# Dense build of a graph kernel: packed step counts, loads behind the products, closing products, one-hots a unit ahead

## The chip, the cores and the metric

One core of a Trainium2 chip runs the whole program in one launch. The metric is the device time of one execution in microseconds; the kernel before takes 6730.56 us (median of three runs, 6724.13 to 6734.07).

## The reference

Four graph layers in a row on 6250 nodes with 64 features and 200,000 edges (`src`, `dst`, `edge_weight`, `edge_attr`), each followed by a residual and a layer norm:

```python
x = _layernorm(x + _L0_gnn_ref(...))   # Chebyshev: three times  segment_sum((h * norm)[src], dst) * norm
x = _layernorm(x + _L1_gnn_ref(...))   # relu([x[src], x[dst], edge_attr, u] @ W1) summed by dst, then an MLP
x = _layernorm(x + _L2_gnn_ref(...))   # twice  segment_sum(edge_weight * h[src], dst), with hyperbolic norms
x = _layernorm(x + _L3_gnn_ref(...))   # segment_sum of (h @ W)[src] * norm, normalised over the nodes
```

Edges are sorted by `dst`, and `dst` is drawn as 6250 times the square of a uniform number: low nodes have very many edges, high nodes few. Rather than gather rows for each of the sums, the kernel first builds two dense 6250 x 6250 matrices from the edges: how many edges lead from each node to each node (bf16), and the sum of their weights (float32). Layers 0, 2 and 3 then are matrix products with them.

## The kernel before

**The build.** A group is 5 destination nodes (1250 groups), a block two groups (`QUAD`), a unit two blocks (313 units, the last with one block). The edges of a group are laid on the 128 partitions. The first 128 edges of each group are fetched beforehand and make the first step of its block; where a group has more, the block gets extra steps, as many as its larger group needs: 591 in all, most of them at the low nodes.

**VectorE** makes for each unit the one-hot vectors of its keys in one instruction (L930, 128x1500), then for each block the one-hot vectors times the weights, split in three bf16 parts (L937, 128x750). An extra step is one 128x750 instruction of each kind. Units use two planes in turn (`first_planes[:, v]`); a plane may be written when TensorE has used it: `first_used` counts blocks and starts at 4. Extra steps use `more_planes`, two per block, with `more_used` starting at 2.

**TensorE** waits for the one-hots, does 4 products of counts for the unit (L1653), and, when the products of VectorE are there, 24 products of weights (L1661); an extra step has 2 and 12. It accumulates in eight PSUM banks: a block takes two, a unit four, so two units are in flight. Before a block's counts it waits for `block_copied`, four blocks back.

**ScalarE** works in batches of five blocks: for a block two copies out of PSUM (L1424, L1425), and once a batch a small copy of the degrees (L1428). Before each block it waits for `first_used` and for `more_used` to reach the number of steps up to that block. **SP** sends each batch to DRAM (two transfers of `dense_w`, every fifth batch one of `dense_c`). **GpSimd** takes the keys and weights of each extra step (L655) into a ring of eight.

**How the engines know the number of steps.** `block_off`, the running number of extra steps before each block, is written to DRAM and read back as one row, `offs_sb`. TensorE and VectorE read five words of it into registers at the head of each pair of units (`offs_of(eng, i * 4, 5)`, L392 in the profile, TENSOR_LOAD), ScalarE five words at the head of each batch. What an engine's sequencer does (loads, register operations, branches, waits on a semaphore against a register) it does in program order, ahead of the engine's own queue.

The order on VectorE per pair is: load; then for each of the two units: one-hots, two products, extra steps. On TensorE: load; then for each unit: counts, weights, extra steps.

## Time and profile before

| | |
|---|---|
| median of three runs | 6730.56 us |
| the profiled execution | 6732.97 us |
| its span | 6731.2 us |
| PE busy / PEld / DVE / ACT / POOL, share of the span | 65% / 50% / 41% / 15% / 30% |
| one-hots and products of units and steps (L930, L937), busy on DVE | 1263 us |
| products of the build (L1653, L1661), busy on PE | 1572 us |
| ScalarE's copies of the build (L1424, L1425) | 760 us |
| build, first one-hots to last product | 194.1 to 1989.0 us |

The columns of the rows further on: in the view by stretches, each engine's busy microseconds in the stretch with the number of its instructions, then the granted share of TensorE's clock, the DMA share and GB/s. In the view of one line: shortest, median and longest duration in ns, and the start of the first and last instruction. In the order of time: start, duration, engine, line, operation, operands, count; in brackets the engine's idle time before it and what ended it. An engine's name with a q is its sequencer. PE's spans are modelled from pipelined products, so a busy PE may still have room.

The build is cut into three stretches by the start of the one-hots of unit 111 (1217.68 us) and of unit 160 (1451.22 us): A with many steps, B with about one a unit, C with hardly any.

### The profile page before, as it was taken

The page shows a single profiled execution, that of the slowest core. Times are in us where ns is not written, and L with a number is a line of the kernel's source. Part 1 is how long each engine was busy: PE and PEld are TensorE (multiplying, and loading weights), DVE is VectorE, ACT ScalarE, POOL GpSimd, SP SyncE. Part 2 cuts the span into 40 slices and gives each one's busy share as a digit, 9 for nine tenths or more (in the row PEclk, how much of TensorE's full clock was granted, in tenths as well). Part 3 has the DMA queues.
Part 4 walks back from the last instruction along what each step waited for, and adds up shares of the span by engine and source line. Part 5 has one row for each costly group of instructions (what it writes and reads, how often), then busy time and mean ns, then how long its engine had stood idle before and what let it go on. Part 6 is the DMA issues. An engine that isn't in the chain of part 4 may idle for free.

```text
span 6731.2 us, 125070 instructions
## 1 busy us (share of the span) xinstructions
PE 4392.5 (65%) x39288; PEld 3365.3 (50%) x39289; DVE 2740.9 (41%) x4741; ACT 1043.3 (15%) x2060; POOL 2006.2 (30%) x2919
## 2 busy tenths in 40 slices
PE   0788888776669999625555555555555567657475
PEld 0566666665559899523333333333333343323275
DVE  8877777765541111323333333333333320120323
ACT  1012223356550000100000000000000000000100
POOL 2433332211000000045655656565656510000000
PEclk6899999999888999755555555555555569989887
DMA  2012333457666898352222222222222259869575
GB/s 74 10 56 71 105 105 113 127 181 220 218 212 268 345 377 346 123 96 63 61 61 61 61 61 61 61 61 61 61 61 62 60 201 418 369 285 418 229 292 194
DMA packets 443170, 1061.56 MB, mean 158 GB/s; under 512 B 127013, under 2 KB 285543, under 8 KB 414216
## 3 DMA queue, kind: packets, MB, share of 16 engines
q1 hardware_dynamic: 390985, 1003.20, 42.2%
q0 software_dynamic: 52096, 57.38, 4.9%
q8 instruction: 30, 0.49, 0.0%
q14 instruction: 59, 0.48, 0.0%
HBM read 815.58 MB, written 244.81 MB: 158 GB/s over the span
## 4 chain that ended last, share of the span: by engine, by line
issue 22%; PE 22%; DVE 20%; another core or an unknown queue 13%; DMA 9%; DVEq 6%; ACT 4%; ACTq 2%; SPq 1%; POOLq 1%; POOL 0%
PE banks L1627 12%; DMA T<-dense_w 8%; DVE X L930 4%; PE banks L1661 3%; DVE T L930 3%; PE banks L1712 2%; DVEq L392 2%; ACTq L392 1%; DVE WORK L1048 1%; ACT WORK L1483 1%; DVE WORK L1032 1%; PE banks L1653 1%; DVEq L930 1%; DVE X L937 1%
## 5 line engine op out<-in xcount | busy, mean ns | idle before, releaser
L695 POOL DMA_INDIRECT WORK<-table,idx x1568 | 1521.6, 970 | 1880.0 <-DVE idx L1054 877.0
L1627 PE MATMUL banks<-WORK,T 125*128 125x192 bf16 (+1 forms) x10000 | 834.8, 247 | 61.4 <-DVE WORK L1098 61.4
L1627 PEld LDWEIGHTS banks<-WORK,T 125*128 125x128 bf16 (+1 forms) x10000 | 832.4, 99 | 63.8 <-issue 47.4
L1588 PE MATMUL banks<-W1c,WORK 128*128 128x128 f32 x1568 | 471.7, 429 | 468.5 <-issue 467.9
L1712 PE MATMUL banks<-T,WORK 125*64 125x391 f32 (+1 forms) x3200 | 575.3, 500 | 228.6 <-DMA T<-dense_w 187.3
L1584 PE MATMUL banks<-T,WORK 128*128 x1568 | 275.3, 293 | 645.4 <-issue 386.2
L1588 PEld LDWEIGHTS banks<-W1c,WORK 128*128 128x128 f32 x1568 | 383.6, 320 | 508.6 <-issue 508.3
L655 POOL TENSOR_TENSOR T<-T 128x6 f32 x1182 | 363.4, 329 | 837.3 <-DVE X L937 685.7
L1661 PE MATMUL banks<-X 128*128 128x125 bf16 x7092 | 549.8, 227 | 62.0 <-DVE X L937 56.5
L1661 PE MATMUL banks<-T 128*128 128x125 bf16 (+1 forms) x7500 | 568.3, 237 | 0.1
L1661 PEld LDWEIGHTS banks<-X 128*128 128x128 bf16 x7092 | 460.9, 116 | 199.9 <-DVE X L937 190.6
L1584 PEld LDWEIGHTS banks<-T,WORK 128*128 128x128 bf16 x1568 | 218.9, 140 | 675.1 <-issue 669.4
L1661 PEld LDWEIGHTS banks<-T 128*128 128x128 bf16 x7500 | 529.9, 119 | 52.4 <-DVE T L937 44.8
L1424 ACT ACTIVATE WORK<-banks 125x504 f32<-125x504 f32 x625 | 378.3, 605 | 1101.7 <-PE banks L1661 964.7
L1712 PEld LDWEIGHTS banks<-T,WORK 125*64 125x64 f32 x3200 | 253.1, 137 | 549.8 <-issue 433.8
L1597 PE MATMUL banks<-WORK 128*128 128x128 bf16 x1568 | 427.2, 272 | 116.9 <-DVE WORK L1048 116.8
L1482 ACT ACTIVATE WORK<-WORK 128x512 bf16<-128x512 f32 x196 | 123.5, 630 | 2382.9 <-issue 1213.0
L1599 PE MATMUL banks<-WORK 128*64 128x128 bf16 x1568 | 462.1, 295 | 0.0
L1032 DVE TENSOR_TENSOR WORK<-banks,WORK 128x512 f32<-128x512 f32 x196 | 135.5, 691 | 738.9 <-remote 652.9
L930 DVE TENSOR_TENSOR T<-X,NORM 128x1500 bf16<-128x1500 bf16 x313 | 294.6, 941 | 332.1 <-issue 211.0
L1653 PE MATMUL banks<-T 128*128 128x250 bf16 x1250 | 219.4, 295 | 318.5 <-DVE T L930 193.7
L1017 DVE TENSOR_TENSOR ACC<-ACC,banks 128x128 f32 x196 | 55.9, 285 | 812.9 <-remote 780.5
(369 smaller groups left out, 4770.4 us busy)
## 6 DMA issues: line engine op xcount, KB each, us to landing
T<-dense_c SPq DMA_DIRECT2D x200, 1562.5 KB, 8.3
T<-dense_w SPq DMA_DIRECT2D x200, 782.0 KB, 10.3
T<-dense_w SPq DMA_DIRECT2D x200, 780.5 KB, 10.4
dense_w<-WORK SPq DMA_DIRECT2D x125, 1093.8 KB
WORK<-rel_rows SPq DMA_DIRECT2D x197, 256.0 KB
WORK<-in_eaT SPq DMA_DIRECT2D x392, 128.0 KB
dense_c<-T SPq DMA_DIRECT2D x13, 3125.0 KB, 14.9
dense_c<-ACC SPq DMA_DIRECT2D x12, 3125.0 KB, 15.1
```

What stands on the lines that cost most here:

```text
L655: last = nc.gpsimd.tensor_tensor(quads[:, ds(slot, 1), :, t].rearrange("p s k -> p (s k)"), lists[:, :, ds(at[t], 1)].rearrange("p k c -> ...
L695: nc.gpsimd.indirect_dma_start(out=g_sb[:, u, c * D:(c + 1) * D], out_offset=None, in_=table, in_offset=bass.IndirectOffsetOnAxis(ap=idx[: ...
L930: return V.tensor_tensor(plane[:, 0:pairs * HOTS].rearrange("p (k n t) -> p k n t", n=LO, t=QUAD), iota2[:, 0:LO, :].unsqueeze(1).to_broad ...
L1424: C.activation(dense_out[0:LO, b0, 2 * b:2 * b + 2, :], both[:, :, KEYS:KEYS + 2 * WCOLS], ACT.Copy)
L1584: T.matmul(z, lhsT, QW12[:, ds(at * 2, P)], start=c in (0, 2), stop=False, skip_group_check=True)
L1588: last = T.matmul(z_sums[:, v, 2 * c * P:2 * (c + 1) * P].rearrange("p (c h f) -> p h c f", c=2, f=D)[:, 0, :, :], ea_sb[:, v, c * P:(c + ...
L1597: T.matmul(banks[:, v, 0:P], parts[:, v, c, 0:2 * D], hots[:, v, c // 2, :, c % 2], start=c == 0, stop=False, skip_group_check=True)
L1599: last = T.matmul(banks[0:D, v, 0:P], parts[:, v, c, 2 * D:3 * D], hots[:, v, c // 2, :, c % 2], start=False, stop=c == CHUNKS - 1, skip_g ...
L1627: last = T.matmul(banks[0:cols, 2 * u + s, 0:3 * D], a_rows[:, u, h * WAYS + s * LO:h * WAYS + s * LO + cols], x123[:, h, :], start=h == 0 ...
L1653: T.matmul(banks[:, bank, 0:KEYS], lows_view(plane, h)[:, t, :], hots_view(plane, h)[:, t, :], start=begins, stop=False, skip_group_check= ...
L1661: last = T.matmul(banks[:, bank, to - low:to + LO + high], keys_view(plane, h)[:, t, j, :], plane[:, first - QUAD * low:past + QUAD * high ...
L1712: last = [T.matmul(banks[c * D:(c + 1) * D, 4 * h + j, 0:n], lt[:, y, :], aw_sb[0:LO, 4 * y + 2 * h + c, j * PIECE:j * PIECE + n], start=f ...
```

## The change

1. The engines no longer read running sums. A row `words_sb` holds one word a unit: the number of extra steps of its first block, and of its second shifted left by 12. VectorE makes it once, from a table that goes through DRAM as the old one did. VectorE and TensorE keep the running number in a register (`steps`) and add to it as they unpack.
2. Both read two words for a pair of units, and no longer at the head of the pair but after the first unit's products (of VectorE) or weights (of TensorE) have been issued, ahead of its extra steps.
3. TensorE ends each block with `close`: a product with one zero column into the block's first bank, which counts up `block_done`. ScalarE waits for that alone and reads no table.
4. VectorE issues the one-hots of unit u+1 ahead of the products and steps of unit u. The number of planes and what each instruction waits for stay the same.

```diff
-        def offs_of(eng, block, n):
-            return loads(eng, offs_sb[0:1, ds(block, n)], 0, BLOCKS * COLS)
+        def offs_of(eng, steps, high, unit, n):
+            _, words = nc.values_load_multi_w_load_instructions(words_sb[0:1, ds(unit, n)], engines=[eng.engine], min_val=0, max_val=COLS << WORD | COLS,
+                                                                skip_runtime_bounds_check_because="they were worked out within them")
+            offs = [bounded(eng, eng.snap(steps))]
+            for word in words:
+                offs.append(bounded(eng, offs[-1] + (word & (1 << WORD) - 1)))
+                eng.reg_alu(high, word, WORD, ALU.logical_shift_right)
+                offs.append(bounded(eng, offs[-1] + eng.snap(high)))
+            eng.reg_mov(steps, offs[-1])
+            return offs
...
+                V.tensor_copy(steps_int, block_more)
...
+                dve.wait_ge(tables_loaded, 32)
+                fin(V.tensor_scalar(words_sb, steps_sb[:, 1:2 * (UNITS + 1):2], WORD, None, ALU.logical_shift_left))
+                at("high steps")
+                V.tensor_tensor(words_sb, words_sb, steps_sb[:, 0:2 * (UNITS + 1):2], ALU.bitwise_or)
...
+                def first_one_hots(u, v):
                     dve.wait_ge(first_used, u * pairs + pairs)
-                    one_hots(plane, pairs, firsts[:, 0, ds(u * pairs, pairs), :, :].rearrange("p b k t -> p (b k) t")).then_inc(first_hots, 1)
+                    one_hots(first_planes[:, v, :], pairs, firsts[:, 0, ds(u * pairs, pairs), :, :].rearrange("p b k t -> p (b k) t")).then_inc(first_hots, 1)
...
+                first_one_hots(dve.snap(0, min_val=0, max_val=0), 0)
                 with dve.Fori(0, UNITS // 2) as i:
-                    offs = offs_of(dve, i * 4, 5)
                     for v in range(2):
-                        unit(i * 2 + v, v, offs[2 * v:2 * v + 3])
+                        first_one_hots(i * 2 + (v + 1), 1 - v)
+                        first_weights(i * 2 + v, v)
+                        if v == 0:
+                            offs = offs_of(dve, steps, high, i * 2, 2)
+                        mores(offs[2 * v:2 * v + 3])
...
-                past = offs_of(act, n * BATCH + 1, BATCH)
...
-                    act.wait_ge(first_used, n * BATCH + (b + 1 + 2 * SLOTS))
-                    act.wait_ge(more_used, past[b] + SLOTS)
+                    act.wait_ge(block_done, n * BATCH + (b + 1))
...
+                def close(bank):
+                    T.matmul(banks[:, bank, 0:1], iota2[:, :, 0], none, start=False, stop=False, skip_group_check=True).then_inc(block_done, 1)
...
+                    with pe.Else():
+                        for h in range(len(offs) - 1):
+                            close(UNIT * v + QUAD * h)
...
                 with pe.Fori(0, UNITS // 2) as i:
-                    offs = offs_of(pe, i * 4, 5)
                     for v in range(2):
-                        unit(i * 2 + v, v, offs[2 * v:2 * v + 3])
+                        unit(i * 2 + v, v, 2)
+                        if v == 0:
+                            offs = offs_of(pe, steps, high, i * 2, 2)
+                        mores(v, offs[2 * v:2 * v + 3])
```

## Rows read from the trace of the kernel before

**Rows 1.** Busy us of PE, PEld, DVE, ACT, POOL; clock, DMA share, GB/s.

```profile
194.13:1217.68 1023.55, 870.62 (x10544) 685.09 (x10544) 780.59 (x1398) 247.06 (x486) 357.27 (x1122) 0.97 0.25 79
1217.68:1451.22 233.54, 184.14 (x2168) 155.85 (x2168) 157.31 (x259) 106.35 (x215) 45.16 (x133) 0.91 0.50 157
1451.22:1989.03 537.81, 367.86 (x4314) 316.67 (x4312) 303.20 (x465) 319.60 (x673) 25.77 (x52) 0.90 0.68 213
```

**Rows 2.** Line 930 by shape in A, B, C: ns min/median/max, first/last start.

```profile
L930 DVE TENSOR_TENSOR X<-X,T x532: 534/549/661, 202.8 to 1216.3; 128x750 bf16<-128x750 bf16 x178
...
L930 DVE TENSOR_TENSOR T<-X,NORM x112: 931/940/984, 194.1 to 1217.7; 128x1500 bf16<-128x1500 bf16 x112
...
L930 DVE TENSOR_TENSOR X<-X,T x56: 546/550/556, 1220.0 to 1446.8; 128x750 bf16<-128x750 bf16 x56
...
L930 DVE TENSOR_TENSOR T<-X,NORM x49: 931/941/955, 1217.7 to 1448.0; 128x1500 bf16<-128x1500 bf16 x49
...
L930 DVE TENSOR_TENSOR T<-X,NORM x153: 940/941/1079, 1451.2 to 1986.0; 128x1500 bf16<-128x1500 bf16 x153
```

**Rows 3.** The chain of waits of stretch C, shares by line.

```profile
by line: ACTq L392 16.6%; issue 15.5%; PE banks L1661 13.0%; DVE T L930 9.7%; DVEq L392 9.1%; ACT WORK L1424 9.0%; ACT ACC L1425 5.1%; PE banks L1653 4.8%; ACT T L1425 4.8%; DMA dense_w<-WORK 2.4%; DVE T L937 2.2%; ACTq L1422 1.7%; DVEq L95
```

**Rows 4.** Order of time (start, us, engine): ScalarE's first copies of two batches.

```profile
1713.83 0.59 ACT L1424 ACTIVATE WORK<-banks 125x504 f32<-125x504 f32 x1 [2.47 <-issue]
...
1721.67 0.59 ACT L1424 ACTIVATE WORK<-banks 125x504 f32<-125x504 f32 x1 [2.45 <-PE banks L1661]
```

**Rows 5.** Register loads (line 392) in A (one row) and in C.

```profile
L392 DVEq TENSOR_LOAD <-X x55: 580/592/3322, 303.9 to 1210.7; - x55
...
L392 PEldq TENSOR_LOAD <-X x77: 579/1582/3056, 1451.1 to 1984.4; - x77
...
L392 DVEq TENSOR_LOAD <-X x76: 580/1992/3276, 1455.9 to 1983.8; - x76
...
L392 ACTq TENSOR_LOAD <-X x61: 540/2297/5641, 1453.1 to 1981.0; - x61
```

**Rows 6.** VectorE in order of time: four steps a unit; H two units on.

```profile
730.50 0.94 DVE L930 TENSOR_TENSOR T<-X,NORM 128x1500 bf16<-128x1500 bf16 x1 [0.88 <-issue]
...
731.58 1.01 DVE L937 TENSOR_TENSOR T<-T,NORM 128x750 bf16<-128x750 bf16 x2
...
732.66 0.55 DVE L930 TENSOR_TENSOR X<-X,T 128x750 bf16<-128x750 bf16 x1
...
745.69 0.94 DVE L930 TENSOR_TENSOR T<-X,NORM 128x1500 bf16<-128x1500 bf16 x1 [0.87 <-issue]
```

**Rows 7.** Register loads of a later stage, four words each.

```profile
L392 PEldq TENSOR_LOAD <-pos_i x48: 327/332/352, 2957.4 to 5388.1; - x48
```

**Rows 8.** TensorE in the same unit and the next, in order of time.

```profile
731.58 0.63 PE L1653 MATMUL banks<-T 128*128 128x250 bf16 x4 [0.99 <-DVE T L930]
...
732.19 1.67 PE L1661 MATMUL banks<-T 128*128 128x125 bf16 x24
...
733.69 0.39 PE L1653 MATMUL banks<-X 128*128 128x250 bf16 x2
...
740.83 0.38 PE L1653 MATMUL banks<-X 128*128 128x250 bf16 x2
...
741.80 0.38 PE L1653 MATMUL banks<-X 128*128 128x250 bf16 x2
```

**Rows 9.** In order of time: VectorE waits for TensorE in stretch C.

```profile
1752.61 1.99 PE L1661 MATMUL banks<-T 128*128 128x125 bf16 x17
...
1754.75 0.94 DVE L930 TENSOR_TENSOR T<-X,NORM 128x1500 bf16<-128x1500 bf16 x1 [4.04 <-PE banks L1661]
```

**Rows 10.** TensorE's queue behind the weights of a unit, and its products there.

```profile
L1688 PEldq COMPARE_BRANCH  x1: 208/208/208, 1737.9 to 1737.9; - x1
...
L1661 PE MATMUL banks<-T x18: 218/224/227, 1737.7 to 1738.8; 128*128 128x125 bf16 x12, 128*128 128x126 bf16 x6
```

**Rows 11.** SP's issue of the load of the steps' table.

```profile
L496 SPq DMA_DIRECT2D X<-offs x1: 248/248/248, 162.6 to 162.6; - x1
```

More of the change, by code:

```diff
@@ L66 @@
 FILL = 3 * HI
+WORD = 12
 EXACT = 256.0
@@ L270, in gnn_kernel @@
         rows_dram = nc.dram_tensor("rows", [P, TABLE], I32).ap()
-        offs_dram = nc.dram_tensor("offs", [P, BATCH], I32).ap()
+        steps_dram = nc.dram_tensor("steps", [P, BATCH], I32).ap()
         edges_dram = nc.dram_tensor("edges", [COLS, P * RECORD], F32).ap()
@@ L309, in gnn_kernel @@
         mores_begun = sem("mores_begun")
-        block_copied = sem("block_copied")
+        block_done, block_copied = sem("block_done"), sem("block_copied")
         x_loaded = sem("x_loaded")
@@ L340, in gnn_kernel @@
                                  "offset", "columns", "span", "count", "small", "kept", "start", "start_int", "large", "more", "block_more", "base", "row_tot",
-                                 "off0", *[f"off{c}" for c in range(1, BATCH + 1)], "delta", "offs_int", "table")
+                                 "off0", *[f"off{c}" for c in range(1, BATCH + 1)], "delta", "offs_int", "table", "high steps")
         at_flag = Steps().stage(1, "most", "all_most", "many", "thrice", "passes", "inexact_int", "passes_int", "rounds")
@@ L396, in loads, with bounded @@
             return [nc.s_assert_within(eng.snap(v & MASK), low, high, skip_runtime_bounds_check_because="they were worked out within them") for v in values]
-        def offs_of(eng, block, n):
-            return loads(eng, offs_sb[0:1, ds(block, n)], 0, BLOCKS * COLS)
+        def bounded(eng, value):
+            return nc.s_assert_within(eng.snap(value & MASK), 0, BLOCKS * COLS, skip_runtime_bounds_check_because="steps are counted up to the last one")
+        def offs_of(eng, steps, high, unit, n):
[8 more added lines that the diff above has]
+            return offs
         def hots_view(plane, h):
@@ L1674, in more, with unit @@
                     last.then_inc(more_used, 1)
-                def unit(u, v, offs):
-                    plane, blocks = first_planes[:, v, :], len(offs) - 1
+                def unit(u, v, blocks):
+                    plane = first_planes[:, v, :]
                     pe.wait_ge(first_hots, u + 1)
@@ L1687, in unit, with mores @@
                         last.then_inc(first_used, 1)
-                    with pe.If(offs[blocks] > offs[0]):
+                def close(bank):
+                    T.matmul(banks[:, bank, 0:1], iota2[:, :, 0], none, start=False, stop=False, skip_group_check=True).then_inc(block_done, 1)
+                def mores(v, offs):
+                    with pe.If(offs[-1] > offs[0]):
                         for h, (begin, past) in enumerate(zip(offs, offs[1:])):
@@ L1694, in unit @@
                                         more(s + 1, 2 * h + 1, UNIT * v + QUAD * h)
+                            close(UNIT * v + QUAD * h)
+                    with pe.Else():
+                        for h in range(len(offs) - 1):
+                            close(UNIT * v + QUAD * h)
+                steps, high = pe.alloc_register("steps"), pe.alloc_register("high")
+                pe.reg_mov(steps, 0)
                 with pe.Fori(0, UNITS // 2) as i:
-                    offs = offs_of(pe, i * 4, 5)
                     for v in range(2):
-                        unit(i * 2 + v, v, offs[2 * v:2 * v + 3])
-                unit(UNITS - 1, 0, offs_of(pe, BLOCKS - 1, 2))
+                        unit(i * 2 + v, v, 2)
+                        if v == 0:
+                            offs = offs_of(pe, steps, high, i * 2, 2)
+                        mores(v, offs[2 * v:2 * v + 3])
+                unit(UNITS - 1, 0, 1)
+                mores(0, offs_of(pe, steps, high, UNITS - 1, 1)[0:2])
                 end()
```

39 lines of the change are left out of this document (25 added, 14 removed).

## The prediction

> **What bounds the kernel now.** The change lies wholly in the build of the dense matrices, so I read only that stage, in this order: its time and busy shares by stretch, the numbers of instructions of each shape, the durations of the register loads, and then single units in the order of time. Write H for the wide one-hot instruction of a unit (128x1500), W for each of its two products (128x750), h and w for the same pair of an extra step.
>
> The build falls into three stretches [rows 1]: A (1023.6 us), B (233.5 us), C (537.8 us). A holds 111 units and 532 extra steps, B 49 units and 56 steps, C 153 units and 3 steps [rows 2], where A's count of H has B's first in it. A is thus 4.8 steps a unit, C practically none. In A VectorE is busy 781 of 1024 us, and its idle time lies between its own instructions: TensorE follows it within about a microsecond [rows 6, 8]. In C nothing is full: PE 368, DVE 303, ACT 320 of 538 us. There the chain of waits has ScalarE's register load as its largest item, 16.6%, with the load of VectorE at 9.1% [rows 3]. The reader is to see that the load is paid for by the engine that stands behind it: ScalarE's batch of five blocks starts at 1713.83 and the next at 1721.67, 7.84 us [rows 4], with a load of typically 2.30 us in it [rows 5]. C's mean is 537.8/153 = 3.52 us a unit, 7.03 a pair of units.
>
> **Part 1: next unit's one-hots first (VectorE, with steps).** Now H starts at 730.50, the first W at 731.58 (1.08 later, since W waits for its own H), h at 732.66, 1.08 after that [rows 6]. Two products issued back to back start 0.47 apart (two take 1.01, one 0.55), so an instruction can start some 0.08 before its predecessor's end. After the change H(u+1), W(u), W(u) wait for nothing of their own: 0.94 - 0.08 + 0.47 + 0.47 = 1.80 from H to h, where it was 2.16. That is 0.36 us a unit, 0.72 a pair. The bounds are 0 (the sequencer's own work fills the gap again) and 0.36. I take the upper end: of those 1.80 us the sequencer needs about 0.5 for three dispatches and 0.9 to reach h.
>
> **Part 2: the load behind the products (VectorE).** Now a pair pays 0.87 us of idle time before its first H [rows 6] when the load takes its usual 0.59 in A [rows 5]: load plus 0.28. Then the load is issued while H and W run. From the spacing of H and h above, the sequencer needs about 0.5 to reach the load and about 0.9 behind it to reach h; the engine has work for 1.80. Unpacking two words (mask, add, shift, add, bound) adds about six register instructions, which I estimate at 0.08 each from 0.045 of execution plus gaps: 0.5. What stays visible is 0.5 + L + 0.5 + 0.9 - 1.8 = L + 0.1. So hiding saves 0.2 a pair. The load itself gets shorter: it fetches two words instead of five. The nearest row is the four-word load of a later stage, 0.33 us on TensorE's queue [rows 7]; the other end is no gain (0.59, and 2.0 in C). I take 0.45 in A, since half of the two-word loads start off the four-word boundary and ScalarE's unaligned ones are slow (2.30, least 0.54 [rows 5]). In B and C DMA traffic is 0.50 and 0.68 [rows 1] and the load's median in C is 1.99 on VectorE, 1.58 on TensorE [rows 5]; for the new one I take 1.2 there, between 0.33 and 2.0. Slow ones occur in A too, a quarter of the time, so the shorter load saves 0.2 to 0.3 a pair. Part 2: 0.45 a pair (bounds 0 and 0.9).
>
> The Trainium skill says otherwise of the load: in "DMA: Bandwidth & Descriptors", section on latency and other measured facts, a `tensor_load` has a floor of about 600 ns. The trace does not bear that out as a floor, with 0.33 for four words. If it held for these loads, the sum below would be smaller by at most 80 pairs x 0.2 = 16 us.
>
> A and B hold 80 pairs. A: 55 x (0.72 + 0.45) = 64; I take 55, as some units wait for quads. TensorE must follow: it needs 2.11 for a unit's counts and weights (731.58 to 733.69) and 0.97 a step (740.83 to 741.80) [rows 8], so 2 x (2.1 + 4 x 0.97) = 12.0 for a pair with four steps each, plus about 1.1 of its own load bubble and 0.3 for closes = 13.4. VectorE takes 15.19 for the pair now (730.50 to 745.69 [rows 6]) and 14.0 then. B has about one step a unit; there ScalarE's and the queues' slow loads count too, and TensorE's pair is 2 x (2.1 + 1.0 + 0.15) + 1.2 = 7.7 against 233.5/24.5 = 9.5 now. Low clock and idle gaps included I take 8.5: 25 x 1.0 = 25. A and B: -80 (bounds -20 and -120).
>
> **Part 3: closes, and ScalarE without loads.** ScalarE's batch becomes 7.84 - 2.3 - 0.1 = 5.4 us, 4.3 per four blocks. It is no bound any more. Each close is one product with one column, behind a weight load: 2 a unit, bounded by 0 and a 0.1 load-and-product pair: 0.2 a pair on TensorE, where it has slack in A.
>
> **Part 4: what is late next in C.** This is the step on which the sign hangs. H(u+1) writes the plane that unit u-1 used, so it waits until TensorE has ended the weights of u-1; and W(u) now stands behind that H on VectorE's queue. TensorE's weights of u wait for W(u). With no steps in between this is a ring through both engines, once a unit: from the end of the weights to H 0.15 (1754.60 to 1754.75 [rows 9]), H to W 0.86, W to the weights 0.61 (W starts at 731.58, they at 732.19 [rows 6, 8]), weights 1.67 [rows 8]; sum 3.29. The lower clock adds: in a slow piece 17 products take 1.99 [rows 9], so 24 some 2.8, 1.1 more than usual, and a granted share of 0.90 [rows 1] with levels of 1.0 and 0.5 means a fifth of the time: +0.2. So 3.45 to 3.5 a unit; I take 6.9 a pair. To this comes TensorE's load, which now stands between even weights and the closes. In the trace TensorE's queue has dispatched the weights and stands at the branch behind them at 1737.9, while the last of them starts at 1738.8 and ends 0.2 later [rows 10]. The new load stands in that place: 1.1 before the weights end. Then L, 0.5 unpacking, 0.5 branch, 0.3 closes and jump, 0.2 waits, 0.6 counts: the odd weights start L + 1.0 after the even ones' end, where the ring alone wants 1.62. With L = 1.2: +0.58. C: 7.45 a pair against 7.03, times 76 = +32 us (bounds: L = 0.33 gives 6.9, -10; L = 2.0 gives 8.3, +96).
>
> **Part 5: once only.** A copy of the counts and two instructions on one partition: at most +1. VectorE's new wait for the tables costs nothing: SP issues their last load at 162.6 [rows 11], and VectorE comes there about 192.
>
> Sum: -55 - 25 + 32 + 1 = -47 us. The profiled execution took 6732.97 (span 6731.2), 2.4 above the median 6730.56; from the median I get 6684.
>
> **The rivals.** (1) *Slower: the ring of C.* If loads stay at 2 us under DMA traffic, or the lower clock level spreads because TensorE idles in each turn, a pair takes 8.3 and C +96; with A and B at -55 that is +42, 6773. It decides from the point where a pair of C costs 8.1, when C gives back the 80 of A and B. For it: the dependence is certain, and C's median loads are 1.6 to 2.0. Against: fewer words, and ScalarE's load gone. The Trainium skill's "TensorE: Matmul & The Clock Gate" (part 1) has the throttled clock as the default that activity lifts; by C's rows the share is 0.90 with TensorE busy 0.68, and it would be no higher. (2) *TensorE becomes the bound in A.* Its 13.4 lies only 0.6 under VectorE's; if unpacking, closes and jumps cost 1.8 more a pair, A gives nothing: -47 + 55 = +8, 6739. (3) *C is freed.* If W does not in fact stand behind H's wait, ScalarE's 5.4 a batch and the DMA traffic (0.68 of 538 = 366 us of full queues) (4.8 a pair) would bound C; the queues are never full throughout, so I take 5.6 a pair: -109 there, -189 in all, 6541. Against it: the order in the code.
>
> **How the numbers follow.** Forecast 0.50 (own range 6645 to 6715), rival 1 0.22, rival 2 0.14, rival 3 0.08, anything else 0.06. Differences within 0.2% (13.5 us) are about what a measurement of this kernel cannot tell from none. Faster: 0.50 + 0.08 + 0.02 = 0.60; slower: 0.22 + 0.06 = 0.28; the same: 0.12. The range leaves out rival 3 and the upper part of rival 1: 6600 to 6760.
>
> **What would show it.** Right: in A, W starts right behind H, and H to h is 1.8; the stretch with steps is 70 to 90 us shorter; in C, H waits for TensorE in nearly every unit, no unit under 3.2 us, ScalarE idle between copies. Wrong: C's units at 2.8 or less (rival 3), TensorE without gaps in A (rival 2), C's pairs above 8 (rival 1).

## The result, and the profile after

The changed kernel takes 6896.14 us (median of eight runs, 6890.32 to 6898.64) against 6734.67 for the kernel before beside it (eight runs, 6724.13 to 6737.47): ratio 1.0241, 95% interval 1.0230 to 1.0252, slower by 161.5 us. The forecast was 6684, range 6600 to 6760. One-hots and products of VectorE are now at lines 951 and 958, TensorE's counts, weights and closes at 1690, 1698 and 1727, the register load at 408 and its unpacking at 410 and 415, ScalarE's copies at 1461 and 1462.

The three stretches of the kernel after, to be held against [rows 1]; same columns:

```profile
193.00:1218.50 1025.50, 848.29 (x10765) 703.80 (x10765) 770.78 (x1398) 247.78 (x485) 392.88 (x1122) 0.97 0.25 79
1218.50:1476.00 257.50, 190.00 (x2269) 165.55 (x2270) 152.71 (x260) 106.29 (x215) 54.98 (x136) 0.88 0.45 142
1476.00:2149.00 673.00, 448.96 (x4617) 377.71 (x4614) 288.70 (x464) 324.67 (x671) 18.75 (x49) 0.77 0.54 171
```

A has hardly moved (2 us), B has grown by 24 us and C by 135; the three together are the whole loss. VectorE's work has not grown in any of them; TensorE's in C has, from 368 to 449 us: some 300 products more, all of them closes, and a granted share of the clock that fell from 0.90 to 0.77.

A unit of A and the step behind it, in the order of time (VectorE, then TensorE):

```profile
731.49 0.94 DVE L951 TENSOR_TENSOR T<-X,NORM 128x1500 bf16<-128x1500 bf16 x1 [0.16 <-issue]
732.35 1.01 DVE L958 TENSOR_TENSOR T<-T,NORM 128x750 bf16<-128x750 bf16 x2
734.35 0.55 DVE L951 TENSOR_TENSOR X<-X,T 128x750 bf16<-128x750 bf16 x1 [1.00 <-issue]
...
739.72 0.94 DVE L951 TENSOR_TENSOR T<-X,NORM 128x1500 bf16<-128x1500 bf16 x1
740.58 1.00 DVE L958 TENSOR_TENSOR T<-T,NORM 128x750 bf16<-128x750 bf16 x2
741.50 0.66 DVE L951 TENSOR_TENSOR X<-X,T 128x750 bf16<-128x750 bf16 x1
```

```profile
732.95 1.66 PE L1698 MATMUL banks<-T 128*128 128x125 bf16 x24
736.02 0.40 PE L1690 MATMUL banks<-X 128*128 128x250 bf16 x2 [1.42 <-issue]
```

W now starts 0.86 behind H, as forecast. In the odd half of a pair (products and steps of the odd unit) H to h is 739.72 to 741.50, 1.78 us: forecast 1.80. But the even half, which has the load behind its products, needs 731.49 to 734.35, 2.86 us. What the sequencers did in that gap (columns: ns min/median/max, first and last start):

```profile
L408 DVEq TENSOR_LOAD <-X x1: 529/529/529, 732.0 to 732.0; - x1
...
L408 PEldq TENSOR_LOAD <-X x1: 539/539/539, 733.6 to 733.6; - x1
```

```profile
L415 DVEq ALU_OP  x11: 40/45/53, 732.8 to 733.5; - x11
L415 PEldq ALU_OP  x11: 32/36/43, 734.4 to 735.4; - x11
L415 DVEq FUSED_REGOPS  x1: 51/51/51, 733.6 to 733.6; - x1
L415 PEldq MOVE  x1: 29/29/29, 735.5 to 735.5; - x1
```

The load itself is short, 0.53 (0.45 was forecast). Behind it come thirteen register instructions (these twelve and one of line 410) and not six. VectorE's load ends at 732.49 and the last of them starts at 733.6. TensorE's run from 734.1 to 735.5; its first products of steps start at 736.02, 1.42 after its weights have ended. The twelve are recorded with 0.03 to 0.05 us each, but the starts of eleven of them spread over nearly 0.8 us on VectorE and 1.0 on TensorE, so one costs about 0.08 and 0.10. The Trainium skill has a reason for the difference: by "Perfetto Trace Analysis", section "Sequencer-only Instruction", the profiler shows only the execution of such an instruction, not its fetch, decode and push. The trace agrees: 0.036 recorded, 0.10 from start to start.

C, in the order of time, first VectorE's H of an odd unit, then TensorE with the pair's weights, closes and counts:

```profile
1898.86 0.94 DVE L951 TENSOR_TENSOR T<-X,NORM 128x1500 bf16<-128x1500 bf16 x1 [2.02 <-PE banks L1698]
...
1903.34 0.94 DVE L951 TENSOR_TENSOR T<-X,NORM 128x1500 bf16<-128x1500 bf16 x1 [2.62 <-PE banks L1698]
```

```profile
1900.32 2.71 PE L1698 MATMUL banks<-T 128*128 128x125 bf16 x24 [0.72 <-DVE T L958]
1905.02 0.21 PE L1727 MATMUL banks<-WORK,X 128*128 128x1 bf16 x2 [2.00 <-issue]
1905.23 1.01 PE L1690 MATMUL banks<-T 128*128 128x250 bf16 x4
1906.04 1.25 PE L1698 MATMUL banks<-T 128*128 128x125 bf16 x10
```

```profile
L415 PEldq ALU_OP  x11: 32/36/43, 1903.6 to 1904.6; - x11
...
L415 PEldq MOVE  x1: 29/29/29, 1904.7 to 1904.7; - x1
```

```profile
L408 PEldq TENSOR_LOAD <-X x1: 2208/2208/2208, 1901.1 to 1901.1; - x1
```

H waits for TensorE's weights in both cases (the ring). The even weights end at 1903.03; TensorE's load (1901.1, 2.21 us) ends at 1903.28, the unpacking runs to 1904.7, then come the branch, the closes and the counts, and the odd weights start at 1906.04: 3.0 after the even ones' end. The ring alone wants 1.62. The forecast's L + 1.0 would give 3.2 here; that it isn't longer is due to this pair, in which slow weights end 1.96 after the load begins and so hide more of it than the 1.1 of the forecast. The mean over all pairs stands further down. And the 24 products take 2.71 where a fast set takes 1.66: those are the two levels of the clock. The chain of waits of C, and the waits (total us, times, longest):

```profile
by line: PE banks L1698 44.5%; issue 27.4%; DVEq L408 9.1%; PE banks L1690 8.5%; DVE T L958 3.6%; PE banks L1727 2.0%; DVE T L951 1.6%; DVEq L958 1.1%; DVEq L951 0.7%; DVEq L415 0.7%; DVEq L989 0.3%; DVEq L410 0.2%; ACT WORK L1461 0.1%; DVE
```

```profile
ACT WORK L1461 <- PE banks L1727: 336.2, 141, 5.2
DVE T L951 <- PE banks L1698: 318.3, 125, 4.8
...
PE banks L1727 <- issue: 149.3, 75, 3.8
...
PE banks L1698 <- DVE T L958: 69.3, 81, 1.2
```

Against [rows 3], ScalarE's load is gone from the chain and next to nothing of ScalarE is left in it (0.1%); in its place stand TensorE's weights (44.5%, 13.0% before) and "issue" (27.4%, 15.5% before), time in which an engine waits for nothing that the profile shows, as where TensorE's closes stand behind the load and its unpacking (149.3 us).

### The profile page after: what moved, and what is told of

Its sections match the earlier page's. It is cut to its first block, busy times and chain, and to the rows that moved or that the text cites. A ratio compares the mean times of both kernels' runs of the same rounds, so it can differ in the third digit from the quotient of the medians.

```text
span 6890.9 us, 127299 instructions
## 1 busy us (share of the span) xinstructions
PE 4459.9 (65%) x39913; PEld 3454.8 (50%) x39914; DVE 2712.1 (39%) x4744; ACT 1050.1 (15%) x2059; POOL 2051.8 (30%) x2919
## 4 chain that ended last, share of the span: by engine, by line
PE 27%; issue 23%; DVE 18%; another core or an unknown queue 14%; DMA 9%; DVEq 6%; ACT 2%; SPq 1%; POOLq 0%; POOL 0%; ACTq 0%
PE banks L1664 12%; DMA T<-dense_w 8%; PE banks L1698 8%; DVE X L951 3%; PE banks L1763 2%; PE banks L1690 2%; DVEq L408 2%; DVE WORK L1087 1%; DVE WORK L1071 1%; ACT WORK L1520 1%; DVE WORK L1085 1%; DVEq L951 1%; DVE T L958 1%; DVE X L958 1%
## 5 line engine op out<-in xcount | busy, mean ns | idle before, releaser
L671 POOL TENSOR_TENSOR T<-T 128x6 f32 x1182 | 410.5, 370 | 807.9 <-DVE X L958 663.8
L1698 PE MATMUL banks<-T 128*128 128x125 bf16 (+1 forms) x7500 | 598.5, 245 | 77.0 <-DVE T L958 76.4
L1698 PEld LDWEIGHTS banks<-T 128*128 128x128 bf16 x7500 | 556.9, 122 | 132.1 <-DVE T L958 118.6
L1698 PEld LDWEIGHTS banks<-X 128*128 128x128 bf16 x7092 | 484.6, 117 | 169.6 <-DVE X L958 159.1
L951 DVE TENSOR_TENSOR X<-X,T 128x750 bf16<-128x750 bf16 x591 | 326.0, 552 | 217.6 <-issue 122.5
```

The costliest lines, as they stand in the source:

```text
L671: last = nc.gpsimd.tensor_tensor(quads[:, ds(slot, 1), :, t].rearrange("p s k -> p (s k)"), lists[:, :, ds(at[t], 1)].rearrange("p k c -> ...
L951: return V.tensor_tensor(plane[:, 0:pairs * HOTS].rearrange("p (k n t) -> p k n t", n=LO, t=QUAD), iota2[:, 0:LO, :].unsqueeze(1).to_broad ...
L1698: last = T.matmul(banks[:, bank, to - low:to + LO + high], keys_view(plane, h)[:, t, j, :], plane[:, first - QUAD * low:past + QUAD * high ...
```

## The experiments

To compare stretches over kernels I cut them by work: A from the first H to the end of unit 111's weights, B to the end of unit 160's, C to the last weights. "Slow" is the share of C's weight products recorded with over 0.265 us; that is a product at the lower clock: in the kernel after 1642 of the 1653 products that start at the lower level take so long, and 11 of the 1983 at the upper one. Microseconds of each profiled execution, then the ratio of times with its 95% interval:

```
                                A       B      C   slow   ratio
before                        1026.9  233.6  534.5  0.17
after                         1029.4  257.5  669.9  0.45  1.0241 [1.0230, 1.0252]
e1_hots_in_place              1062.5  252.9  557.1  0.28  1.0128 [1.0111, 1.0145]
e2_products_first             1025.3  244.9  551.4  0.26  1.0036 [1.0022, 1.0050]
e3_only_ahead                  998.7  233.6  601.4  0.32  1.0048 [1.0032, 1.0065]
e4_only_closes                1034.4  234.0  510.6  0.22  0.9957 [0.9943, 0.9972]
e5_five_words                  973.0  230.8  576.2  0.25  0.9972 [0.9963, 0.9982]
e6_packed_at_head             1116.2  271.4  687.2  0.51  1.0396 [1.0379, 1.0414]
e7_fillers                    1029.9  253.3  629.2  0.23  1.0171 [1.0154, 1.0188]
e8_products_first_five_words   993.8  224.7  497.7  0.17  0.9885 [0.9867, 0.9904]
e11_both_behind                966.6  218.8  498.6  0.17  0.9844 [0.9827, 0.9860]
e12_four_units                 972.2  216.4  492.7  0.18  0.9838 [0.9822, 0.9855]
e13_live_ops_tensor           1056.0  265.4  685.9  0.48  1.0320 [1.0302, 1.0337]
e14_live_ops_vector           1015.0  248.2  620.2  0.42  1.0117 [1.0097, 1.0138]
e15_live_ops_both             1049.7  269.4  692.0  0.50  1.0316 [1.0295, 1.0337]
e16_four_behind                955.4  210.7  498.6  0.22  0.9812 [0.9795, 0.9828]
```

The first theory was rival 1: the ring of C, closed by the order H(u+1), W(u). Its rival: the packed words, by their unpacking.

**e1_hots_in_place**: the kernel after, with each H directly ahead of its own products.

```diff
-                        first_one_hots(i * 2 + (v + 1), 1 - v)
+                        first_one_hots(i * 2 + v, v)
                         first_weights(i * 2 + v, v)
```

> The changed kernel with one part undone: the one-hots of unit u stand again directly before its own products. Ring theory (the loss comes from products that stand behind the next unit's one-hots, which wait for TensorE): stretch C falls from 8.8 us a pair to 6.6 to 7.0, as only TensorE's load bubble is left, and the total to about 6740. Rival theory (load, unpacking and closes in TensorE's path make the loss): C stays above 8.2 a pair and the total above 6850.

Measured: 6821.18 us (before 6738.05), between the two expectations: C takes 7.3 us a pair. The ring goes and C gives back 113 of its 135, A loses 33. But the kernel is still slower than before by 83 us, so the order is not the whole cause.

**e2_products_first**: the kernel after, with the two calls swapped, so that W(u) no longer stands behind the wait of H(u+1).

```diff
-                        first_one_hots(i * 2 + (v + 1), 1 - v)
                         first_weights(i * 2 + v, v)
+                        first_one_hots(i * 2 + (v + 1), 1 - v)
```

> The changed kernel with two calls swapped: the products of unit u come first, the one-hots of u+1 behind them, still ahead of the steps of u. Ring theory: the products no longer wait for TensorE, the ring spans two units, C falls to 6.6 to 7.0 a pair; with steps the head start remains, so the total is at or a little below the run with one-hots in place, 6720 to 6745. Rival theory: above 6850.

Measured: 6761.34 us, 16 above the range expected. C gives back 118, A keeps what it had, B gives back 13: one line moved is worth 135 us of the 161. And still the whole is not faster than before.

**e3_only_ahead**: the kernel before, with H(u+1) ahead of W(u) alone.

```diff
+                first_one_hots(dve.snap(0, min_val=0, max_val=0), 0)
                 with dve.Fori(0, UNITS // 2) as i:
                     offs = offs_of(dve, i * 4, 5)
                     for v in range(2):
+                        first_one_hots(i * 2 + (v + 1), 1 - v)
                         unit(i * 2 + v, v, offs[2 * v:2 * v + 3])
```

> The kernel before with the one part alone: one-hots of u+1 ahead of the products of u; five-word loads at the head of the pair, ScalarE reads its table, no closes. Ring theory: slower than before by itself, by 60 to 120 us (6795 to 6855), nearly all of it in C, whose granted clock falls towards 0.77. Rival theory: about 6700, faster by the 0.36 us a unit in A, since nothing is in TensorE's path.

Measured: 6770.80 us, a smaller loss than expected. A gains 28 and C loses 67, and the granted share from 1550 to 1950 us is 0.81. Of the 135 us of C the order by itself explains half.

**e4_only_closes**: the kernel before, with TensorE's closes; ScalarE waits for `block_done` and reads no table.

```diff
-                past = offs_of(act, n * BATCH + 1, BATCH)
...
+                    act.wait_ge(block_done, n * BATCH + (b + 1))
...
+                            close(UNIT * v + QUAD * h)
```

> The kernel before with the closes alone: TensorE closes blocks, ScalarE reads no table; order and loads as before. Ring theory: closes are harmless and ScalarE, the bound of C before, is freed: C falls from 7.0 to about 6.2 a pair, total 6660 to 6690. Rival theory (closes cost as much as they free): 6725 to 6760.

Measured: 6714.38 us, less of a gain than expected. C gains 24, A loses 7. The largest item of [rows 3] was ScalarE's load with 16.6% of C, some 89 us; taking it away returned a quarter of that. What came in its place, in the waits of 1550 to 1950 us of e4 (total us, times, longest):

```profile
ACT WORK L1423 <- PE banks L1676: 91.7, 61, 4.5
DVE T L931 <- PE banks L1660: 79.0, 46, 3.5
DVE T L931 <- issue: 67.7, 67, 3.8
PE banks L1652 <- DVE T L931: 63.1, 34, 3.4
...
ACT WORK L1423 <- DMA dense_w<-WORK: 46.3, 17, 6.5
```

VectorE and TensorE wait for each other and for their own loads, and ScalarE for the stores that empty its buffers.

**e5_five_words**: the kernel after, with the packing undone. Both engines read five running sums again, behind the first unit's products and weights as in the kernel after; closes and order stay.

```diff
-                            offs = offs_of(dve, steps, high, i * 2, 2)
+                            offs = offs_of(dve, i * 4, 5)
...
-                            offs = offs_of(pe, steps, high, i * 2, 2)
+                            offs = offs_of(pe, i * 4, 5)
```

> The changed kernel with the packing alone undone: five words of running sums as before, still read behind the first unit's products; closes and one-hots ahead kept. Unpacking theory (what the ring does not explain is the dozen register instructions between the load and the closes, 0.1 us each on TensorE): the pair loses 1.0 us of them, C falls from 8.9 to about 8.0, A and B together by 30, total 6790 to 6820. Place theory (it is the load behind the weights, however short the unpacking): within 20 us of the changed kernel, 6870 or more.

Measured: 6716.26 us (before 6733.19): 180 us less than the kernel after, faster than before. The unpacking theory had asked for 76 to 106 us less, so it has the right cause and too small a price: A and B give 83 for the 30 expected, C 94 for the 68 or so. Where the clock is full and the loads are short, its C shows the ring bare, in the order of time:

```profile
1851.40 0.94 DVE L931 TENSOR_TENSOR T<-X,NORM 128x1500 bf16<-128x1500 bf16 x1 [1.99 <-PE banks L1670]
...
1852.86 1.66 PE L1670 MATMUL banks<-T 128*128 128x125 bf16 x24 [1.10 <-DVE T L938]
...
1854.66 0.94 DVE L931 TENSOR_TENSOR T<-X,NORM 128x1500 bf16<-128x1500 bf16 x1 [1.41 <-PE banks L1670]
...
1856.12 1.51 PEld L1670 LDWEIGHTS banks<-T 128*128 128x128 bf16 x24 [0.98 <-DVE T L938]
...
1857.94 0.94 DVE L931 TENSOR_TENSOR T<-X,NORM 128x1500 bf16<-128x1500 bf16 x1 [1.41 <-PE banks L1670]
...
1859.40 1.65 PE L1670 MATMUL banks<-T 128*128 128x125 bf16 x24 [1.10 <-DVE T L938]
...
1861.20 0.94 DVE L931 TENSOR_TENSOR T<-X,NORM 128x1500 bf16<-128x1500 bf16 x1 [1.40 <-PE banks L1670]
```

H starts every 3.26 to 3.28 us, weights 1.46 behind it, the next H 0.14 behind their end. The forecast's ring had 3.29.

**e6_packed_at_head**: the kernel after, with the packed words read at the head of the pair on both engines.

```diff
                 with dve.Fori(0, UNITS // 2) as i:
+                    offs = offs_of(dve, steps, high, i * 2, 2)
                     for v in range(2):
```

> The changed kernel with the place alone undone: packed words, but read and unpacked at the head of the pair on both engines. Place theory: closes and counts no longer wait for the load, C falls to about 8.0 a pair and the total to 6790 to 6820. Unpacking theory: the same register instructions stand in front of the one-hots now and of the counts; the total stays at 6860 to 6900, A is worse than in the changed kernel by up to 50.

Measured: 7001.01 us, the slowest of all and above both expectations. So the place behind the products is a gain, here 87 us in A alone; what costs is what was put there. This run moves both engines' loads at once; e11 below moves TensorE's alone, with plain words, and gains too. The view that the new place of TensorE's load was the damage is refuted.

**e7_fillers**: the kernel after, with twelve products of zeros on TensorE ahead of the closes of each odd unit without steps. It tests what the lower clock costs, since TensorE idles there in any case.

```diff
                     with pe.Else():
+                        for k in range(FILLERS if v == 1 else 0):
+                            T.matmul(banks[:, UNIT * v + QUAD, 0:LO], iota2[:, :, 0], WORK[:, 7900:7964].bitcast(BF16)[:, 0:LO], start=False, stop=False, skip_group_check=True)
```

> The changed kernel with 12 added products by zeros (125 columns each) on TensorE in the second unit of a pair where it has no extra steps, before its closes, so in the time in which TensorE waits for the ring. They add nothing to the sums. Clock theory (half of C's weights run at the lower level because TensorE idles in each turn, which costs 0.3 us a unit or more): granted share in C rises from 0.77 to 0.9 or more, C falls by 20 to 45 us. Ring alone (clock is a bystander or can't be lifted so): C unchanged or up to 60 us longer, share at 0.77 to 0.82.

Measured: 6847.84 us, 48 less than the kernel after, with more work. The stretch 1550 to 1950 us of before, after and e7:

```profile
1550.00:1950.00 400.00, 271.38 (x3218) 234.15 (x3218) 223.24 (x342) 241.07 (x509) 14.44 (x30) 0.91 0.70 217
```

```profile
1550.00:1950.00 400.00, 263.55 (x2701) 221.73 (x2701) 169.75 (x272) 191.51 (x396) 11.58 (x31) 0.77 0.56 176
```

```profile
1550.00:1950.00 400.00, 283.87 (x3522) 251.39 (x3519) 182.57 (x292) 208.12 (x429) 14.41 (x31) 0.89 0.58 183
```

The granted share went from 0.77 to 0.89 and C from 669.9 to 629.2. Read pair by pair (means of 74 pairs of C), the two sets of weights went from 4.28 to 3.77 us and the two gaps between them only from 4.61 to 4.54, so the gain lies where a faster clock would put it. At least 41 of the 135 us are thus the price of the clock: TensorE idles in each turn of the ring and at each unpacking, the clock falls to its lower level (1.2 GHz) in more places, and the slower weights lengthen the ring in turn. The Trainium skill has the first half of this in "TensorE: Matmul & The Clock Gate", part 1, an idle engine dropping to the lower clock. That products of zeros bring the clock back, this run shows.

**e8_products_first_five_words**: the kernel before with closes, W(u) ahead of H(u+1), and five words, read behind the products on VectorE and at the head on TensorE.

```diff
+                        first_weights(i * 2 + v, v % 2)
+                        first_one_hots(i * 2 + (v + 1), 1 - v % 2)
+                        if v == 0:
+                            offs = offs_of(dve, i * 4, 5)
+                        mores(offs[2 * v:2 * v + 3])
```

> A version put together from what helped: closes; products of u, then one-hots of u+1, then steps; five words of running sums, read behind the one-hots on VectorE and at the head of the pair on TensorE. Ring and unpacking theories together: A at about 1000 us (as with the one-hots alone ahead), B 230, C at 6.5 to 6.75 a pair, total 6670 to 6695, faster than both kernels and than the closes alone (6714). If the head start of the one-hots is worth nothing without the ring: 6705 to 6720.

Measured: 6650.25 us (before 6733.19), 20 below the range expected, the first that is faster by over 1%; all three stretches gain (33, 9, 37).

**e9_ops_tensor and e10_ops_vector** added twelve register additions behind the load of e5, on one engine each.

```diff
                             offs = offs_of(pe, i * 4, 5)
+                            for _ in range(OPS):
+                                pe.reg_alu(spare, spare, 1, ALU.add)
```

> The kernel of the run with five words (6716), with 12 register additions that nothing reads behind the load on TensorE's queue only, as many as the unpacking has there. If the register instructions on TensorE's sequencer are what made the change slow: at 0.1 us each 1.2 us a pair, C rises from 7.6 to about 8.7 and its granted clock falls to 0.80 or less, A rises by 25 to 55 us, total 6830 to 6890. If not they but the wait for a register's value or the packed table itself: within 25 us of 6716.

> The same with the 12 additions on VectorE's queue only (0.08 us each, 0.95 a pair). In C VectorE's queue waits for TensorE anyway for 1.2 us or more a unit, so nothing there (within 15 us); in A, where VectorE is the bound, 0.3 to 0.9 us a pair: 20 to 50 us. Total 6735 to 6775. Rival (VectorE's unpacking is the larger part of the loss): above 6800.

Measured: 6685.14 and 6687.67 us against 6697.33, ratios 0.9986 [0.9976, 0.9997] and 0.9982 [0.9973, 0.9992]. The traces show no such instructions; nothing used their result, so they were presumably dropped before the program ran. Both are repeats of e5 (0.9972) and tell nothing of the theory, but they tell how well the stretches repeat: A 972.3 and 971.5, B 230.7 and 230.9, C 577.6 and 575.9, within 1.5 us of e5's. e13 to e15 repeat the test with live ones.

**e11_both_behind**: e8 with TensorE's load behind its first weights too.

```diff
-                    offs = offs_of(pe, i * 4, 5)
                     for v in range(2):
-                        unit(i * 2 + v, v, offs[2 * v:2 * v + 3])
+                        unit(i * 2 + v, v, 2)
+                        if v == 0:
+                            offs = offs_of(pe, i * 4, 5)
+                        mores(v, offs[2 * v:2 * v + 3])
```

> The fastest version so far (products first, five words, closes) with TensorE's load behind its first weights too. In A TensorE then has work queued while it loads: A falls from 994 to about 975, as in the run with five words. In C the load delays the closes and the next counts and nothing else bounds them: C between 6.4 and 6.9 a pair. Total 6625 to 6665 against 6650.

Measured: 6589.03 us (before 6697.33), below the range expected. Its gain over e8 lies in A (27) and B (6), none in C. Beside e2 it is the second measurement of the packing, as it is e2 with five words: 59, 26 and 53 us less, 138 in all. The ring makes the packing dearer in C: with it the same step costs 56, 27 and 94 (kernel after against e5).

**e12_four_units**: e8 with one load of nine words for four units.

```diff
-                with dve.Fori(0, UNITS // 2) as i:
-                    for v in range(2):
+                with dve.Fori(0, UNITS // 4) as i:
+                    for v in range(4):
...
-                            offs = offs_of(dve, i * 4, 5)
+                            offs = offs_of(dve, i * 8, 9)
```

> The fastest version so far with one load of nine words for four units instead of five for two, on VectorE and TensorE. Half of the loads go: in C at 1.6 to 1.8 us each, of which TensorE sees about 1.0 above its head start, so 0.4 a pair and 30 us; A saves 0.2 a pair, 10 us. Total 6605 to 6630. If the DMA traffic is already the bound in C (share 0.73 with closes alone): 6640 or more.

Measured: 6588.10 us, 17 below the range expected. Half the loads gain 22 in A and 8 in B, but only 5 in C, where a load of nine words takes 2.3 to 2.5 us on average against 1.6 to 1.8 for five.

**e13_live_ops_tensor, e14_live_ops_vector, e15_live_ops_both**: e5 with a chain of register operations behind the load whose result is the third running sum, so that they stay, on TensorE, on VectorE and on both.

```diff
                             offs = offs_of(pe, i * 4, 5)
+                            pe.reg_alu(mixed, offs[2], salt, ALU.bitwise_xor)
+                            for _ in range(OPS - 1):
+                                pe.reg_alu(mixed, mixed, salt, ALU.bitwise_xor)
```

> The kernel with five words (A 973, B 231, C 576 in three profiles), with 13 live register instructions between TensorE's load and its closes, about as many as the unpacking has. Sequencer theory (TensorE): 1.3 us a pair stand between weights and closes; C's pair goes from 7.6 to 8.6 or more, granted clock in C to 0.80 or less, A up by 20 to 50; C + 75 to 100 us, total + 100 to 150 over the run with five words. Rival (it is the register waits or the packed table): within 15 us of it.

> The same with 13 live register instructions behind VectorE's load only. They stand beside VectorE's queued one-hots and products. A + 10 to 50 us, since the load and they outlast the queued 1.8 us; C within 10 us, as VectorE waits for TensorE there. Rival (VectorE's side is the larger part): total + 80 or more over the run with five words.

> Both together. If the register instructions are the whole difference between the run with five words and the changed kernel, this repeats the changed kernel: A 1025 to 1035, B 255 to 260, C 650 to 690, ratio to before 1.02 to 1.028. If it stays below 1.012, something else of the packing (two-word loads, the register carried from pair to pair) has a part.

Measured: 6916.91, 6778.57 and 6914.31 us against 6700.63. The chain of e13 in one pair (ns min/median/max, first and last start), and its stretch of C:

```profile
L1725 PEldq ALU_OP  x9: 34/34/34, 730.5 to 731.3; - x9
```

```profile
1550.00:1950.00 400.00, 260.39 (x2662) 220.55 (x2662) 168.29 (x269) 188.28 (x389) 17.87 (x38) 0.76 0.53 168
```

Some 1.4 us of register work a pair, on TensorE alone, costs 83, 35 and 110 us against e5, 228 where 100 to 150 had been expected, and more than the packing as built (56, 27, 94), with the same fall of the granted share (0.76). It is also somewhat more register work: from the load's end to the branch, in C, it is 0.25 us in e5, 1.47 in the kernel after and 1.64 here. On VectorE alone it costs 42, 17 and 44. e14's C was expected unchanged, and that was wrong; its 103 us are also above the 80 that had been set as the sign of VectorE's side being the larger, but TensorE's is more than twice that. Both together cost no more than TensorE's (e15's stretches and ratio all lie somewhat above the ranges expected): the two delays lie beside each other, and the longer one counts. So the loss comes from register instructions behind the load, TensorE's first; no packing is needed for it.

**e16_four_behind**: e11 with nine words for four units.

```diff
-                        unit(i * 2 + v, v, 2)
+                        unit(i * 4 + v, v % 2, 2)
                         if v == 0:
-                            offs = offs_of(pe, i * 4, 5)
+                            offs = offs_of(pe, i * 8, 9)
```

> Closes; products first, then next one-hots; one load of nine words for four units, behind the first unit's products on VectorE and its weights on TensorE. The two gains of the last runs (ratio 0.984 each against 0.9885) together: A 955 to 965, B 215, C 485 to 495, ratio 0.980 to 0.983. If they are the same gain: 0.984.

Measured: 6576.09 us against 6700.63, ratio 0.9812 [0.9795, 0.9828], the best version, though its C (498.6) is no better than e11's and outside the range expected. A stretch of its C (columns as above) and its chain of waits:

```profile
1450.00:1800.00 350.00, 259.59 (x3179) 230.71 (x3177) 203.09 (x320) 223.05 (x466) 17.12 (x33) 0.85 0.75 235
```

```profile
by line: DMA dense_w<-WORK 37.5%; PE banks L1670 23.3%; issue 14.5%; PE banks L1662 7.2%; ACT ACC L1434 4.8%; ACT T L1434 4.6%; ACT WORK L1433 3.5%; SPq L507 1.5%; PE banks L1686 1.3%; ACTq L1431 0.6%; DVEq L393 0.3%; DVE T L938 0.2%; ACTq 
```

The largest item is now the stores of the dense matrix, 37.5%, at a DMA share of 0.75; of the register loads 0.3% is left in the chain.

## Why the prediction was wrong, step by step

**The step that failed** is in part 2: "Unpacking two words (mask, add, shift, add, bound) adds about six register instructions, which I estimate at 0.08 each: 0.5". The trace has thirteen, 1.1 us on VectorE and 1.4 on TensorE. Each value that is bounded or copied costs an instruction beside the arithmetic, and TensorE's take 0.10 and not 0.08. Part 4 used the same 0.5 for the odd weights of C. The kernel after against e5 prices the whole step at 56 + 27 + 94 = 177 us by stretches, 180 by the medians; e13 shows the mechanism without the packing.

Part 4's sum for the odd weights can be laid beside the traces term by term (means of 74 pairs of C, in us, from the end of the even weights to the start of the odd ones):

```
                                    forecast   after     e5
load begins before that end           -1.1     -1.25   -1.16
the load                               1.2      1.51    1.70
from its end to the branch             0.5      1.47    0.25
branch, closes, counts, waits          1.6      1.25    1.39
sum                                    2.2      2.98    2.18
```

The other gap of the pair, from the odd weights to the next even ones, has no load in it and is the bare ring: 1.63 and 1.62 measured, 1.62 forecast.

The forecast against the change without packing (e5), and against the change as it is:

```
        forecast   e5 - before   after - before
A         -55         -54             +3
B         -25          -3            +24
C         +32         +42           +135
sum       -48         -15           +162
```

- Part 1 (H to h 2.16 to 1.80) was right in its mechanism: 1.78 in the odd half of the pair. By itself (e3) it gives A 28 us, where 55 x 0.72 = 40 had been counted.
- That e5's A agrees with the forecast (-54, -55) is partly luck. The forecast charged 0.5 a pair for unpacking, which e5 doesn't have, and credited a shorter load, which e5 doesn't have either; by its own terms e5 should have gained 0.72 + 0.68 = 1.40 a pair, 77 us.
- Part 2, the load: 0.53 in the median where 0.45 was taken, in A. The long ones among them did not go: A's mean on VectorE is 0.95, and 0.96 before, so the 0.2 to 0.3 a pair counted for the shorter load did not come. In C its mean is 1.29 on VectorE and 1.47 on TensorE where 1.2 was taken, against 1.45 and 1.67 for five words in e5. So two words save 0.15 to 0.2 us a load there, and 1.1 to 1.4 is paid for them. The reason given for 0.45, that loads off the four-word boundary are slow, does not show: the loads that start on it and off it have the same median in A (0.53) and the same mean on TensorE in C (1.46).
- TensorE in A: the pair was put at 13.4 us, 0.6 below VectorE's 14.0. With 0.9 more of unpacking it is 14.3, and VectorE's own is 14.6. The pair of [rows 6] now takes 15.24 (H from 731.49 to 746.73), 15.19 before, 14.31 in e5. So A gives nothing, as rival 2 said, but not quite on its terms: the 0.9 is half of the 1.8 that it asked for, and its sign, TensorE without gaps, is not there (TensorE stands idle for 1.42 us while its sequencer unpacks). Register work on either engine alone costs A something, 83 us on TensorE (e13) and 42 on VectorE (e14).
- B was forecast at -25 and is -3 even without packing (e5); e11, without the ring, gives -15. The ring of C already holds in B, which I had not counted there. That is argued from the sums, no run isolates it.
- Part 3 was right that closes are cheap (0.17 us for one, 0.21 for two together) and that ScalarE would not bound: its 336 us of waits in C are spare time. e4's C shows -24 and its A +7, with nothing else changed.
- Part 4, the ring, was right in its mechanism and its turn (3.27 measured, 3.29 forecast). C without packing is at +42 for +32; here the sum is a like one, as e5's longer load (1.70 for 1.2) stands in for the 0.5 of unpacking.
- The clock: 0.2 a unit was counted for a lower level that stays as rare as before (0.90). The longer idle time of TensorE brought it to 0.77, and e7 prices that at 41 us or more. Rival 1 named this spread and put a pair at 8.3; the 74 pairs take 8.88. Its 3.0 from even to odd weights came true (2.98); the two sets of weights, 3.7 with the forecast's share of the lower clock, took 4.28.

The order and the packing make a square of four kernels, all with closes and both loads behind: neither 0.9844 (e11), the order H(u+1), W(u) alone 0.9972 (e5), the packing alone 1.0036 (e2), both 1.0241. Each is a loss by itself, and in C they cost 78 and 53 us apart but 171 together.

So what rivals 1 and 2 said of C and A came true together, and slower had 0.28. The range ended at 6760, since each bound took the 0.5 of unpacking as fixed; even with every part at its worst bound the sum is +77, 6808. The term should have had ends of its own: the number of instructions was the one quantity that no row of before showed.

The 94 us that the packing costs in C divide, by the same 74 pairs, into 0.80 a pair of longer gap (2.18 to 2.98), some 61 us, and 0.44 of slower weights (3.84 to 4.28), some 33. What stays open: how much of the longer gap is again the clock, since counts and closes lie in it, and why B gains so little.

## What to carry to other kernels

Count the register instructions that a control word costs, one by one, and charge each with the distance between two starts, not with its recorded duration; behind a load on the path, thirteen of them (1.1 to 1.4 us) outweigh three words saved (0.2). When an instruction is issued ahead to fill a gap, put it behind the work that others wait for: one pair of lines swapped turned 135 us of loss back, and with the plain words gave a kernel 1.6% faster than before (e11), 1.9% with one load for four units (e16). A dependence ring costs twice on TensorE, once as waiting and once as a lower clock in every turn.

## What the runs showed of the hardware

- ScalarE's five-word loads of the kernel before took 0.55 us in the median of every fourth batch (31 loads) and 2.28 to 2.33 in the three others (94 loads, none under 1.7); the batches start five words apart, so every fourth start falls on a multiple of 16 bytes. VectorE's and TensorE's, which start four words apart, take 0.58 to 0.59 in the median of A. No run isolates the alignment from the rest, and the two-word loads of the kernel after, every second of which starts off such a multiple, show no difference.
- The same load is longer where there is more DMA traffic. GpSimd's of sixteen words takes 1.07 us in the median in A of e16 (DMA share 0.27), and 3.68 in its C (0.75 in the stretch above); no run varies the traffic alone. C of e16, with the nine words of TensorE and VectorE:

```profile
L393 POOLq TENSOR_LOAD <-X x51: 1057/3678/4889, 1359.2 to 1609.0; - x51
L393 PEldq TENSOR_LOAD <-X x39: 842/2682/4149, 1357.3 to 1855.8; - x39
L393 DVEq TENSOR_LOAD <-X x38: 837/2944/4107, 1367.1 to 1855.1; - x38
```

- Register instructions whose result nobody uses don't reach the chip: twelve behind the load in the kernels of e9 and e10, none in their traces.
- A count in TensorE's own order costs two closing products a unit, 0.21 us together in C; the shortest register loads on TensorE's queue take 0.33 ([rows 7]).
